# Grouping ScalarE's exponentials and ReLUs in twos from the fourth segment on, in a graph attention layer

## The chip, the cores and the metric

The kernel runs on one Trainium2 chip, on all 8 of its cores. Each core has its own 1024 of the 8192 rows (items) and all 8192 entities, and the cores don't talk to each other. The metric is the device time of the slowest core in microseconds (us).

## What is computed

One layer of graph attention, with a residual and a layer norm behind it:

```python
Wh = x @ W;  We = ent @ W                       # x, ent: 8192 x 64, W: 64 x 64
scores = (Wh @ a1)[:, None] + (We @ a2)[None, :]  # 8192 x 8192
e = where(scores > 0, scores, 0.2 * scores)
e = where(adj > 0, e, -9e15)
attention = softmax(e, axis=1)
h = attention @ ent + x
x = layernorm(x + elu(h), axis=-1)
```

## The kernel before

A core keeps its scores turned: 128 places of the partitions are entities (127 of them real, one is a guard row), 1024 columns are the core's rows. There are 65 such tiles, in five segments of 2, 10, 12, 17 and 24 tiles, which begin at tiles 0, 2, 12, 24 and 41. A segment has its own guard (a shift that keeps the exponentials in range), found by VectorE from the codes of its tiles; the "fourth segment" of the change begins at tile 24, and the fifth, the last, at tile 41.

The work of one tile k has two forms, which a planner's shares choose (`BY_ACT[k]`):

- **A tile of ScalarE.** ScalarE writes a ReLU of 128 x 1024 into one of three slots of PSUM (`relu`, L412). TensorE adds the masked scores onto it (`score`, L577, two matmuls of 512 columns; the first six tiles of the last segment have two more, L583, for the guard row). ScalarE reads the slot and writes the exponential into a slot of `probs` (`exponential`, L419).
- **A tile of VectorE.** TensorE writes the scores alone into the slot, VectorE turns them into arguments in `probs` (`make_expo`, L826), and ScalarE exponentiates those in place (`exponential`, L422). There is no ReLU. In the last two segments these are tiles 27, 31, 35, 39, 43, 45, 48, 50, 53, 55, 58, 60 and 63.

Two tiles behind (`LAG`), TensorE multiplies the exponentials with the entities (`weigh`, L597, four fp32 matmul instructions per tile in the trace) and sums them in pairs of tiles (`add_up`, L613, eight per pair). For 14 tiles of the last segment (41 to 50 and 55 to 58) GpSimd issues DMAs that add the exponentials up in place of the matmuls (L390, L394).

The three slots of PSUM are given out in the order of a list `USES`: the tiles, and between them a few other uses (`LARGEST`, `BETA`, `SUMS`, `ENT`). A use takes the slot of the use three before it. So the ReLU of a tile waits until the use three places before has been read: by an exponential of ScalarE, or by `make_expo` of VectorE. Each engine works through its own list strictly in order. ScalarE's loop over `USES` does at place u first the exponential of u, and then the ReLU of place u + 3 (`RELU_AHEAD`). Behind tile 25 and tile 42 it evicts the sums of the segment before (L442, L449); at the use `SUMS` it copies the turned sums (`keep_sums`, L453 and L455); and behind tile 49 it exponentiates the small tile `scale` (L490), for which VectorE waits at L887.

TensorE's loop does at tile q: `score(q)`, then `score(q + 1)` at once where q + 1 is a tile of VectorE and the next use, then `weigh(q - 2)` and, at the end of a pair, `add_up`. At the use `SUMS` (between tiles 45 and 46 in the last segment) it turns the evicted sums (L630, L639), and at `ENT` (between 59 and 60) it sums the entities (L540).

Of the kernel before, what the change touches and what calls it, by code (L numbers as in the profile page):

```python
# [33 lines left out]
Z_SLOTS = 3  # L34
RING = 8
RELU_AHEAD = 3
GUARD_STEPS = 4
BETA_AT = 2
EVICT_AT = 1
# [14 lines left out]
def on_act(s):  # L54

    length, share = SEGMENTS[s], 1 - ON_ACT[s]
    return [int((i + 1) * share + 0.001) == int(i * share + 0.001) for i in range(length)]


def build_program(n_rows, n_entities, n_features):  # L60
# [7 lines left out]
    FIRST = [sum(SEGMENTS[:s]) for s in range(S + 1)]  # L68
# [17 lines left out]
    BY_ACT = [a for s in range(S) for a in on_act(s)]  # L86
# [34 lines left out]
    with ExitStack() as ctx:  # L121
# [94 lines left out]
        def scores(slot):  # L216
            return z[:, slot].rearrange("p h n -> p (h n)")
# [63 lines left out]
        def in_part(part):  # L281
            return slice(part * CB, (part + 1) * CB)
# [12 lines left out]
        TILE, S8, LARGEST, BETA, SUMS, ENT = range(6)  # L295
        USES = [(S8, 0), (LARGEST, 0), (BETA, 0)]
# [15 lines left out]
        def wait_slot_free(engine, u):  # L312

            if u >= Z_SLOTS:
# [3 lines left out]
                elif kind == LARGEST:  # L318
                    engine.wait_ge(guard_step, GUARD_STEPS * q + 1)
                elif kind == BETA:  # L320
# [10 lines left out]
        def wait_probs_free(engine, k):  # L331

            before = BEFORE[PAIR[k]]
            if before is not None:
                engine.wait_ge(probs_used, before + 1)
                for q in [q for q in ADDED if PAIR[q] == before]:
                    n = ADDED.index(q)
                    engine.wait_ge(den_added[n % ACCUMULATORS], 16 * (n // ACCUMULATORS + 1))

        @block.sync  # L340
        def _(sp):
            sp.dma_start(w_in, W).then_inc(small_in[0], 16)
            def load_ent(part):
                tiles = slice(T_PARTS[part], T_PARTS[part + 1])
                sp.dma_start(ent_sb[:, tiles], ent[:, tiles]).then_inc(ent_in[part], 16)

            load_ent(0)
            sp.dma_start(x_sb[:], x.rearrange("(p b) f -> p b f", b=RB)).then_inc(x_in, 16)

            for part in range(1, PARTS):  # L350
                sp.wait_ge(adj_in[ENT_AFTER_PIECE[part]], 16)
                load_ent(part)

            for s in WITH_ROW:
                first = FIRST[s] + ROW_TILES[s]
                sp.wait_ge(beta_row_made, s + 1)
                for half in range(HALVES):
                    at = 2 * P // 4 + half * P // 4
                    row = beta_row[at:at + 1, s % 2, :].rearrange("p (o n) -> p o n", o=1)
                    sp.dma_start(mask[GUARD_ROW:GUARD_ROW + 1, first:FIRST[s + 1], half_cols(half)],  # L360
                                 row.broadcast_to([1, FIRST[s + 1] - first, BANK])).then_inc(beta_in[s], 16)
            sp.wait_ge(res_made, 1)
            sp.dma_start(out.rearrange("(p b) f -> p b f", b=RB), res).then_inc(out_done, 16)
            sp.wait_ge(out_done, 16)
# [35 lines left out]
        @block.scalar  # L400
        def _(act):
            def wait_t(k):

                if k < T_TILES[T_PART[k]] + Z_SLOTS:
                    act.wait_ge(t_ready, T_PART[k] + 1)

            def relu(u):

                k = USES[u][1]
                wait_t(k)  # L410
                wait_slot_free(act, u)
                nc.scalar.activation(scores(u % Z_SLOTS), s8_row[:], ACT.Relu, bias=t_8[:, k:k + 1]).then_inc(relu_made, 1)  # L412

            def exponential(k, slot):
                wait_t(k)
                if BY_ACT[k]:
                    act.wait_ge(z_made, k + 1)
                    wait_probs_free(act, k)
                    ins = nc.scalar.activation(probs_of(k), scores(slot), ACT.Exp, bias=t_2[:, k:k + 1])  # L419
                else:  # L420
                    act.wait_ge(expo_made, NTH[k] + 1)
                    ins = nc.scalar.activation(probs_of(k), probs_of(k), ACT.Exp, bias=t_col[:, k:k + 1])  # L422
                ins.then_inc(probs_made, 1)

            def keep_beta_row(s, slot):

                act.wait_ge(beta_spread, s + 1)
                if s == 0:
                    act.wait_ge(setup_pe, 3)
                if s >= 2:  # L430

                    act.wait_ge(z_made, FIRST[s - 2] + ROW_TILES[s - 2])
                    if s - 2 in WITH_ROW:
                        act.wait_ge(beta_in[s - 2], 16 * HALVES)
                nc.scalar.activation(beta_row[P // 2:P, s % 2], z[P // 2:P, slot, 0], ACT.Copy).then_inc(beta_row_made, 1)  # L435

            def evict_acc(s):

                act.wait_ge(weighed, s + 1)
                if s > 0:  # L440
                    act.wait_ge(sums_turned, s)
                nc.scalar.activation(acc_sb[:], acc[:], ACT.Copy).then_inc(acc_evicted, 1)  # L442

            def evict_den(s):

                act.wait_ge(probs_used, PAIR[FIRST[s + 1] - 1] + 1)
                if s > 0:
                    act.wait_ge(sums_turned, s)
                nc.scalar.activation(den_sb[:], acc_den[:], ACT.Copy).then_inc(den_evicted, 1)  # L449

            def keep_sums(s, slot):
                act.wait_ge(sums_turned, s + 1)
                nc.scalar.activation(num_seg[:, s].rearrange("p (h c) f -> p c h f", h=HALVES),  # L453
                                     z[:, slot, 0].rearrange("p (c h f) -> p c h f", c=CB, h=HALVES), ACT.Copy)
                nc.scalar.activation(den_parts[:, s].rearrange("p (c q) -> p c q", c=CB),  # L455
                                     z[:, slot, 1].rearrange("p (c q w) -> p c q w", c=CB, q=4)[:, :, :, 0], ACT.Copy
                                     ).then_inc(sums_kept, 1)

            act.dma_start(a_in[:], a).then_inc(small_in[1], 16)
            nc.scalar.preload_act_table_set("natural_log_exp_and_others")  # L460
            act.wait_ge(dve_consts, 1)
            nc.scalar.activation(act_warm[:], ones[:, 0:1], ACT.Exp)
            act.wait_ge(s8_spread, 1)
            nc.scalar.activation(s8_row[:], scores(0), ACT.Copy).then_inc(s8_kept, 1)  # L464

            act.wait_ge(s8_kept, 1)
            for u in range(RELU_AHEAD):
                if USES[u][0] == TILE and BY_ACT[USES[u][1]]:
                    relu(u)
            for u, (kind, q) in enumerate(USES[:-1]):  # L470
                evicts = kind == TILE and SEG[q] > 0 and q == FIRST[SEG[q]] + EVICT_AT
                if kind == TILE:
                    exponential(q, u % Z_SLOTS)
                elif kind == BETA:
                    keep_beta_row(q, u % Z_SLOTS)
                elif kind == SUMS:
                    keep_sums(q, u % Z_SLOTS)

                if evicts:
                    evict_acc(SEG[q] - 1)  # L480
                if u + RELU_AHEAD < len(USES):
                    next_kind, next_q = USES[u + RELU_AHEAD]
                    if next_kind == TILE and BY_ACT[next_q]:
                        relu(u + RELU_AHEAD)
                if evicts:
                    evict_den(SEG[q] - 1)
                if kind == TILE and q == FIRST[S - 1] + JOIN_AT - 2:

                    act.wait_ge(scale_args, 1)
                    nc.scalar.activation(scale[:], scale[:], ACT.Exp).then_inc(scale_made, 1)  # L490
            evict_den(S - 1)
            evict_acc(S - 1)
            for part in range(2):
                act.wait_ge(h_made, part + 1)
                nc.scalar.activation(e_h[:, in_part(part)], h[:, in_part(part)], ACT.Exp).then_inc(elu_made, 1)
            act.wait_ge(var_made, 1)
            nc.scalar.activation(stat[:, 1, :], stat[:, 0, :], ACT.Ln).then_inc(log_made, 1)
            act.wait_ge(log_made, 1)
            nc.scalar.activation(stat[:, 1, :], stat[:, 1, :], ACT.Exp, scale=-0.5).then_inc(rstd_made, 1)
# [184 lines left out]
        def _(dve):  # L684
# [109 lines left out]
            def make_guard(s):  # L794

                def then(ins):
                    ins.then_inc(guard_step, 1)
                    steps[0] += 1
                    dve.wait_ge(guard_step, s * GUARD_STEPS + steps[0])
                steps = [0]  # L800
# [224 lines left out]
```

## Time and profile before

| | before |
|---|---|
| median of 3 runs | 201.76 us (201.74 to 201.88) |
| the profiled execution's own time | 200.64 us |
| its slowest core's span | 199.1 us |
| spans of the 8 cores | 196.7 to 199.1 us |
| TensorE busy in the span | 151.5 us (76%) |
| ScalarE busy | 136.0 us (68%) |
| VectorE busy | 129.9 us (65%) |
| GpSimd busy | 32.8 us (16%) |

All rows below are of core 1, the slowest of the profiled execution. Times count from the start of its span. A row of the timeline gives the start, the duration, the engine, the line of the kernel, the instruction with its output and input, and how many instructions are merged in it; behind it in brackets stands the idle time just before, if the engine waited, and what ended the wait. In the rows L412 is a ReLU, L419 the exponential of a ScalarE tile, L422 that of a VectorE tile, L826 VectorE's work on a tile, L577 the scores and L597 the product with the entities. Which tile a row belongs to is counted from the program's order. Successive instructions of an engine overlap a little in the rows, so the step from start to start is what an instruction costs its queue, and not its duration.

### The profile page before, as it was taken

The numbers are of one execution on the slowest core, as the hardware profiler recorded it, in microseconds if no ns is written. First come the engines' busy times: TensorE is split into PE (matmuls) and PEld (weight loads), VectorE is DVE, ScalarE is ACT, GpSimd is POOL, SyncE is SP. The second block draws the span as 40 slices with busy tenths as digits, with TensorE's granted clock in tenths as the row PEclk, the third lists the DMA queues.
The fourth block names the chain that finished last, engine by engine and source line by source line (L and its number), as shares of the span: only waits on it lengthen the run. The fifth ranks groups of instructions, "written<-read, shape, count | busy, mean of one in ns | idle before, by whom it ended". The sixth has DMA issues, their size and how long they took to land.

```text
span 199.1 us, 2870 instructions; the slowest of 8 cores (196.7 to 199.1 us)
## 1 busy us (share of the span) xinstructions
PE 151.5 (76%) x785; PEld 39.2 (20%) x785; DVE 129.9 (65%) x255; ACT 136.0 (68%) x144; POOL 32.8 (16%) x51
## 2 busy tenths in 40 slices
PE   1405340289997699969999999899999989999700
PEld 0104100211312122312213212221133212222200
DVE  3296679648997897978948695731224494760494
ACT  2003124278897988767999998779899999994210
POOL 7940000000000000000000000000587733600000
PEclk9999999999999999999999999999999999999975
DMA  4999999999999999999999500000579994990001
GB/s 61 200 168 174 163 173 229 222 175 174 184 165 180 173 164 179 178 177 166 186 169 175 106 0 0 0 2 11 211 194 188 195 199 87 193 208 5 3 0 54
DMA packets 5738, 27.34 MB, mean 137 GB/s; under 512 B 892, under 2 KB 986, under 8 KB 4442
## 3 DMA queue, kind: packets, MB, share of 16 engines
q0 software_dynamic: 4752, 24.38, 68.2%
q1 hardware_dynamic: 826, 2.77, 5.6%
q8 instruction: 7, 0.11, 0.2%
q14 instruction: 9, 0.07, 0.2%
q10 hardware_dynamic: 144, 0.00, 0.0%
HBM read 36.49 MB, written 0.26 MB: 185 GB/s over the span
## 4 chain that ended last, share of the span: by engine, by line
PE 45%; DMA 21%; DVE 18%; issue 10%; ACT 2%; POOL 2%; DVEq 1%; another core or an unknown queue 0%; ACTq 0%; POOLq 0%
DMA mask<-adj 21%; PE acc L597 20%; PE z L577 11%; PE acc_den L613 8%; DVE largest L784 4%; DVE mask L768 3%; POOL mask L383 2%; DVE t_raw L716 2%; DVE largest L712 2%; PE z L583 1%; ACT probs L419 1%; DVE largest L792 1%; PE z L549 1%; PE z L630 1%; PE acc_den L623 1%
## 5 line engine op out<-in xcount | busy, mean ns | idle before, releaser
L412 ACT ACTIVATE z<-s_row,t 128x1024 f32<-128x1024 f32 x48 | 53.5, 1114 | 9.1 <-DVE t_max L804 6.0
L597 PE MATMUL acc<-probs,ent_sb 128*64 128x512 f32 x204 | 54.7, 624 | 0.2 <-ACT probs L422 0.2
L419 ACT ACTIVATE probs<-z,t 128x1024 f32<-128x1024 f32 x39 | 42.9, 1108 | 10.0 <-PE z L577 5.8
L577 PE MATMUL z<-mask,score_weights 128*128 128x512 bf16 x130 | 39.4, 396 | 4.4 <-ACT beta_row L435 3.8
L768 DVE TENSOR_SCALAR mask<-mask,w_col 128x1024 bf16<-128x1024 bf16 x65 | 28.9, 481 | 10.1 <-DMA mask<-adj 9.6
L784 DVE TENSOR_TENSOR largest<-largest,mask 128x2048 bf16<-128x2048 bf16 (+1 forms) x24 | 28.7, 1197 | 0.7 <-DVE mask L768 0.5
L613 PE MATMUL acc_den<-probs,ones 128*1 128x512 f32 x188 | 25.8, 591 | 0.0
L826 DVE SCALAR_TENSOR_TENSOR probs<-s_row,t_neg,z 128x1024 f32<-128x1024 f32 x12 | 15.3, 1278 | 15.0 <-PE z L577 15.0
L390 POOL DMA_DIRECT2D mask<-mask x3 | 1.7, 556 | 129.2 <-ACT mask L419 127.8
L422 ACT ACTIVATE probs<-probs,t_col 128x1024 f32<-128x1024 f32 x12 | 13.7, 1145 | 6.5 <-DVE probs L826 6.5
L577 PEld LDWEIGHTS z<-mask,score_weights 128*128 128x128 bf16 x130 | 8.7, 98 | 42.2 <-issue 40.0
L597 PEld LDWEIGHTS acc<-probs,ent_sb 128*64 128x64 f32 x204 | 10.7, 136 | 22.2 <-issue 22.2
L549 PE MATMUL z<-ident_bf,largest 128*128 128x128 bf16 x40 | 3.8, 254 | 14.3 <-DVE largest L792 14.3
L597 PE MATMUL acc<-mask,ent_sb 128*64 128x512 f32 x56 | 14.4, 612 | 0.1
L826 DVE SCALAR_TENSOR_TENSOR mask<-s_row,t_neg,z 128x1024 f32<-128x1024 f32 x5 | 6.4, 1279 | 11.1 <-PE z L583 8.3
L379 POOL TENSOR_TENSOR largest<-largest,ent_sb 128x320 f32<-128x320 f32 x11 | 12.8, 1163 | 0.0
L464 ACT ACTIVATE s_row<-z 128x1024 f32<-128x1024 f32 x1 | 1.0, 1025 | 14.8 <-PE z L533 14.8
L383 POOL DMA_DIRECT2D mask<-adj x19 | 10.2, 630 | 0.3 <-issue 0.3
L419 ACT ACTIVATE mask<-z,t 128x1024 f32<-128x1024 f32 x9 | 9.9, 1101 | 0.3 <-PE z L583 0.3
L804 DVE TENSOR_REDUCE t_max<-z 128x8 f32<-128x1024 f32 x5 | 6.1, 1225 | 5.1 <-PE z L549 5.1
L394 POOL DMA_DIRECT2D mask<-mask x7 | 6.6, 949 | 8.9 <-ACT mask L422 6.3
L583 PE MATMUL z<-beta_row,ones_bf 1*128 1x512 bf16 x36 | 7.6, 421 | 0.0
(116 smaller groups left out, 118.1 us busy)
## 6 DMA issues: line engine op xcount, KB each, us to landing
mask<-adj POOLq DMA_DIRECT2D x8, 1280.0 KB, 76.2
mask<-mask POOLq DMA_DIRECT2D x10, 512.0 KB, 4.9
mask<-adj POOLq DMA_DIRECT2D x4, 768.0 KB, 35.7
mask<-probs POOLq DMA_DIRECT2D x4, 512.0 KB, 7.4
mask<-adj POOLq DMA_DIRECT2D x3, 512.0 KB, 25.5
ent_sb<-ent SPq DMA_DIRECT2D x1, 1312.0 KB, 15.3
mask<-adj POOLq DMA_DIRECT2D x1, 1024.0 KB, 76.4
ent_sb<-ent SPq DMA_DIRECT2D x1, 768.0 KB, 7.6
```

Source lines behind the costliest of these rows:

```text
L379: nc.gpsimd.tensor_tensor(ent_parts, before, ent_sb[:, k:k + CHUNK, :], ALU.add).then_inc(ent_added, 1)
L383: pool.dma_start(mask[:, at:end, :], adj[c, :, i:i + end - at, :]).then_inc(adj_in[q], 16)
L412: nc.scalar.activation(scores(u % Z_SLOTS), s8_row[:], ACT.Relu, bias=t_8[:, k:k + 1]).then_inc(relu_made, 1)
L419: ins = nc.scalar.activation(probs_of(k), scores(slot), ACT.Exp, bias=t_2[:, k:k + 1])
L422: ins = nc.scalar.activation(probs_of(k), probs_of(k), ACT.Exp, bias=t_col[:, k:k + 1])
L577: mm = pe.matmul(z[:, slot, half], score_weights[:], mask[:, k, half_cols(half)], start=not BY_ACT[k], stop=True, skip_group_check=True)
L583: mm = pe.matmul(z[:, slot, half], ones_bf[at:at + 1, :], beta_row[at:at + 1, s % 2, :], start=False, stop=True, skip_group_check=True)
L597: mm = pe.matmul(acc[half * F:(half + 1) * F, :], ent_sb[:, k, :], probs_of(k)[:, half_cols(half)], start=(k == FIRST[s]), stop=(k == FIRS ...
L613: mm = pe.matmul(acc_den[at:at + 1, :], ones[:, 0:1], probs_of(q)[:, half_cols(half)], start=(PAIR[q] == FIRST_ADDED_UP[s]), stop=True, sk ...
L768: nc.vector.tensor_scalar(mask[:, k, :], mask[:, k, :], 0.0, w_col[:, k:k + 1], ALU.is_gt, ALU.mult).then_inc(code_made, 1)
L784: nc.vector.tensor_tensor(to, before, mask[:, first:last + 1], ALU.max).then_inc(largest_made, 1)
L826: nc.vector.scalar_tensor_tensor(out=probs_of(k), in0=s8_row[:], scalar=t_neg8[:, k:k + 1], in1=scores(Z_OF[k]), op0=ALU.max, op1=ALU.add) ...
```

## The change

From the fourth segment on, ScalarE's list is put in another order. Where place u is a tile of ScalarE at or behind `FIRST[3]` = 24, the next use is the next tile, and no ReLU is outstanding from before, the ReLU of u + 3 is left for the next place, which then does its own exponential first and then the ReLUs of u + 3 and u + 4. No instruction is added or removed, and the lists of the other engines stay as they are.

```diff
+FIRST_TWO = 3
...
+            next_relu = RELU_AHEAD
+
+            def relus_until(u):
+
+                nonlocal next_relu
+                for r in range(next_relu, min(u, len(USES) - 1) + 1):
+                    if USES[r][0] == TILE and BY_ACT[USES[r][1]]:
+                        relu(r)
+                next_relu = max(next_relu, u + 1)
+
...
+                two = kind == TILE and USES[u + 1] == (TILE, q + 1) and BY_ACT[q] and q >= FIRST[FIRST_TWO] \
+                    and next_relu == u + RELU_AHEAD
                 if evicts:
                     evict_acc(SEG[q] - 1)
-                if u + RELU_AHEAD < len(USES):
-                    next_kind, next_q = USES[u + RELU_AHEAD]
-                    if next_kind == TILE and BY_ACT[next_q]:
-                        relu(u + RELU_AHEAD)
+                if not two:
+                    relus_until(u + RELU_AHEAD)
```

The order that this gives differs from the one before in these places only. E is an exponential of a ScalarE tile, e that of a VectorE tile, R a ReLU:

```
        before                                   after
29..33  E29 R32 E30 R33 e31                      E29 E30 R32 R33 e31
44..47  E44 R46 e45 R47 sums E46                 E44 e45 R46 R47 sums E46
46..49  E46 R49 E47 e48                          E46 E47 R49 e48
49..52  E49 R52 scale e50 E51                    E49 scale e50 R52 E51
51..54  E51 R54 E52 e53                          E51 E52 R54 e53
54..57  E54 R57 e55 E56                          E54 e55 R57 E56
56..59  E56 R59 E57 e58                          E56 E57 R59 e58
61..64  E61 R64 E62 e63                          E61 E62 R64 e63
```

## Rows read from the trace of the kernel before

**Rows 1.** The page, part 4: the chain that ended last, by engine.
```profile
PE 45%; DMA 21%; DVE 18%; issue 10%; ACT 2%; POOL 2%; DVEq 1%; another core or an unknown queue 0%; ACTq 0%; POOLq 0%
```

**Rows 2.** Busy time by window: window, length, PE, PEld, DVE, ACT, POOL, clock, DMA.
```profile
144.00:156.00 12.00, 12.00 (x56) 3.79 (x56) 3.84 (x3) 11.68 (x13) 9.90 (x12) 1.00 0.86 185
156.00:162.00 6.00, 5.21 (x22) 1.23 (x20) 4.67 (x8) 5.54 (x7) 3.90 (x5) 1.00 1.06 199
```

**Rows 3.** Timeline of ScalarE, ReLU of tile 46 to the exponential of tile 48.
```profile
145.25 1.12 ACT L412 ACTIVATE z<-s_row,t 128x1024 f32<-128x1024 f32 x1
146.31 1.14 ACT L422 ACTIVATE mask<-mask,t_col 128x1024 f32<-128x1024 f32 x1
147.35 1.10 ACT L412 ACTIVATE z<-s_row,t 128x1024 f32<-128x1024 f32 x1
...
148.94 1.11 ACT L419 ACTIVATE mask<-z,t 128x1024 f32<-128x1024 f32 x1
150.14 1.12 ACT L412 ACTIVATE z<-s_row,t 128x1024 f32<-128x1024 f32 x1
151.19 1.10 ACT L419 ACTIVATE probs<-z,t 128x1024 f32<-128x1024 f32 x1
152.19 1.14 ACT L422 ACTIVATE probs<-probs,t_col 128x1024 f32<-128x1024 f32 x1
```

**Rows 4.** Timeline of TensorE in segment four: scores of tiles 30 and 31, then 32.
```profile
112.22 1.04 PE L577 MATMUL z<-mask,score_weights 128*128 128x512 bf16 x4
...
116.03 0.60 PE L577 MATMUL z<-mask,score_weights 128*128 128x512 bf16 x2
```

**Rows 5.** Timeline around tile 38: TensorE's scores, then ScalarE's exponential.
```profile
129.41 0.60 PE L577 MATMUL z<-mask,score_weights 128*128 128x512 bf16 x2
...
130.17 1.11 ACT L419 ACTIVATE probs<-z,t 128x1024 f32<-128x1024 f32 x1 [1.40 <-PE z L577]
```

**Rows 6.** Timeline of VectorE: its work on tiles 45 and 53.
```profile
144.92 1.28 DVE L826 SCALAR_TENSOR_TENSOR mask<-s_row,t_neg,z 128x1024 f32<-128x1024 f32 x1 [3.54 <-PE z L583]
...
160.02 1.27 DVE L826 SCALAR_TENSOR_TENSOR probs<-s_row,t_neg,z 128x1024 f32<-128x1024 f32 x1
```

**Rows 7.** Timeline of ScalarE: ReLU of 52, scale, exponential of 53.
```profile
155.46 1.12 ACT L412 ACTIVATE z<-s_row,t 128x1024 f32<-128x1024 f32 x1
156.51 0.22 ACT L490 ACTIVATE scale<-scale 128x40 f32<-128x40 f32 x1
...
161.38 1.15 ACT L422 ACTIVATE probs<-probs,t_col 128x1024 f32<-128x1024 f32 x1 [0.37 <-DVE probs L826]
```

**Rows 8.** Timeline of TensorE: scores of 46 to 64, with one product (155.59).
```profile
147.53 0.59 PE L577 MATMUL z<-mask,score_weights 128*128 128x512 bf16 x2
...
149.39 1.04 PE L577 MATMUL z<-mask,score_weights 128*128 128x512 bf16 x4
...
152.22 1.04 PE L577 MATMUL z<-mask,score_weights 128*128 128x512 bf16 x4
...
155.59 1.08 PE L597 MATMUL acc<-probs,ent_sb 128*64 128x512 f32 x4
156.72 1.02 PE L577 MATMUL z<-mask,score_weights 128*128 128x512 bf16 x4
...
160.13 0.59 PE L577 MATMUL z<-mask,score_weights 128*128 128x512 bf16 x2
161.16 0.59 PE L577 MATMUL z<-mask,score_weights 128*128 128x512 bf16 x2 [0.44 <-ACT probs L419]
...
167.19 1.04 PE L577 MATMUL z<-mask,score_weights 128*128 128x512 bf16 x4
...
170.02 0.60 PE L577 MATMUL z<-mask,score_weights 128*128 128x512 bf16 x2
...
175.61 1.04 PE L577 MATMUL z<-mask,score_weights 128*128 128x512 bf16 x4
...
179.57 0.60 PE L577 MATMUL z<-mask,score_weights 128*128 128x512 bf16 x2
```

## The prediction

> **What bounds the kernel now.** I read the page first. Its chain that ended last lies on TensorE for 45% of the span and on ScalarE for 2% [rows 1], so a shorter ScalarE is worth little by itself, and only what reaches TensorE's queue counts. Then the busy time by windows, for the stretch in which the order changes: from 144 to 156 us TensorE is busy for all of 12.00 us while ScalarE has 11.68; from 156 to 162 us TensorE has 5.21 of 6.00 and ScalarE 5.54 [rows 2]. So TensorE sets the pace, with ScalarE just behind it, and for six microseconds ScalarE sets it. Last the timelines of ScalarE, VectorE and TensorE side by side, where I assigned each row to its tile and walked the new order through. The granted clock is 1.00 in both windows, the higher level (2.4 GHz), so TensorE's durations are carried over as they are.
>
> **What an order costs on ScalarE.** From start to start: an exponential and the ReLU that takes the slot it has just read, 1.20 us (148.94 to 150.14); a ReLU and whatever follows, 1.05 us (150.14 to 151.19); two exponentials, 1.00 us (151.19 to 152.19); an exponential and a ReLU that doesn't need it, 1.04 us (146.31 to 147.35, behind tile 45, whose slot VectorE had freed) [rows 3]. Before, E R E R takes 1.20 + 1.05 + 1.20 + 1.05 = 4.50 us. In the new order, E E R R takes 1.00 + 1.04 + 1.05 + 1.05 = 4.14 us. No row shows two ReLUs in a row that wait for nothing; I take the 1.05 us that a ReLU costs ahead of every other instruction, with 1.04 and 1.20 us as ends, the nearest being the steps just named. So ScalarE saves about 0.36 us where a full group of four forms. Where only one ReLU is there, E R E e becomes E E R e, 3.25 to 3.09 us (0.16), and E R e becomes E e R, 0.16 to 0.20 us. That is what the change gives. Its price is that each ReLU that was moved comes one exponential later, so TensorE can begin its scores only later, and that an exponential moved forward can be too early for its input.
>
> The rule that speaks against even this saving is in the Trainium skill, page Advanced Engine Details and Errata, section The Read-Write Bubble: on ScalarE and VectorE the memory latency shows between any two instructions, as they aren't pipelined across instructions. By that the step is the same whether the ReLU depends on the exponential or not, and grouping saves nothing there. The rows show 1.20 us in the one case and 1.04 us in the other, so I go by the rows. What the rule would make of the time is the second rival below.
>
> **Tiles 29 to 33.** The scores of tiles 30 and 31 begin at 112.22 us, those of 30 are there some 0.60 us later (the length of two such matmuls) [rows 4], and an exponential starts 0.16 us after the scores for which it waits (E38: 129.41 + 0.60 = 130.01, then 130.17 [rows 5]); so E30 starts near 112.98 instead of following E29 at once, R32 at 114.02 and R33 at 115.07, done at 116.2. TensorE takes up tile 32 at 116.03 [rows 4], and R32 is done by 115.1; before tile 33 TensorE still has these scores and a product to do. Nothing reaches TensorE: 0. If that cover were gone the loss would be at most the one exponential, 1.0 us.
>
> **Tile 45, the first term.** In the new order e45 stands ahead of R46. Its input is VectorE's work on tile 45, which runs from 144.92 to 146.20 and which itself waited for TensorE's scores [rows 6]. ScalarE starts 0.09 us after VectorE is done (160.02 + 1.27 = 161.29, then 161.38) [rows 6, 7], so e45 starts at 146.29, the 146.31 of before [rows 3]. R46, which filled this gap from 145.25 on, is now done behind e45: it starts at 146.29 + 1.04 = 147.33 and ends at 148.45. TensorE starts the scores 0.14 us after a ReLU for which it waits (155.46 + 1.12 = 156.58, then 156.72) [rows 7, 8], so the scores of tile 46 start at 148.59 instead of 147.53 [rows 8]: +1.06 us. Behind this wait on TensorE stand the products of tile 44 and all that follows, and they can't be brought forward, as its list is in order. Behind e45's wait on ScalarE stand R46, R47, the copies of the sums and E46, which starts at 149.97 instead of 148.94.
>
> **Tiles 46 to 49, the second term.** With 1.06 us, tiles 47 and 48 are scored from 149.39 + 1.06 = 150.45 on. E47 starts at 150.45 + 0.60 + 0.16 = 151.21. R49 follows 1.04 us later, at 152.25 (before 150.14), ends at 153.37 and lets TensorE go on at 153.51. TensorE would be free for it at 152.22 + 1.06 = 153.28 [rows 8]. So +0.23 us, together +1.29.
>
> **Tiles 49 to 55, a term that cancels.** e48 starts at 153.30, R51 at 154.34, E49 at 155.39, the scale at 156.39, e50 at 156.52 (0.13 us behind the small scale), R52 at 157.56, done at 158.68. TensorE scores tile 52 at 158.82, though it is free from 155.59 + 1.01 + 1.29 = 157.89 on: late by 2.10 us against 156.72. E51 starts at 158.61, E52 at 159.61, R54 at 160.65, and tile 54 is scored at 161.91, 1.78 us late against 160.13. But before, TensorE stood a second time here: tile 55 needs the slot that E52 reads, and came only at 161.16 with 0.44 us of idle ahead [rows 8]. Now E52 is done long before, and tile 55 follows tile 54 by 0.54 us, at 162.45: +1.29 us again. So the 0.8 us that TensorE lost to ScalarE in this window before [rows 2] are the place where the shorter ScalarE pays, and they pay for this stretch's own later ReLUs and for nothing more. VectorE's work on tile 53 stays at 160.0, as the scale comes 0.1 us earlier and its input later. The DMAs that GpSimd issues wait for the exponentials of tiles 41 to 50 and 55 to 58, which move by no more than TensorE does.
>
> **Tiles 56 to 59, the third term.** The same figure as for tile 49: E57 now stands ahead of R59 and needs scores that start at 167.19 + 1.29 = 168.48. E57 starts at 169.24, R59 at 170.28, done at 171.40, TensorE at 171.54; TensorE would be free at 170.02 + 1.29 = 171.31 [rows 8]. +0.23 us, together +1.52. (TensorE's work from tile 57 to tile 59 is 170.02 - 167.19 = 2.83 us; the way over ScalarE is 0.60 + 0.16 + 1.04 + 1.12 + 0.14 = 3.06 us.)
>
> **Tiles 54 to 57 and 61 to 64.** R57 waits for one exponential more and is done at about 167.0, with tile 57 scored at 168.48: 0. E62 needs scores from 175.61 + 1.52 on and starts at 177.89, R64 is done at 180.05, and tile 64 comes at 179.57 + 1.52 = 181.09 [rows 8]: 0. Behind tile 64 nothing has changed, and the tail moves with TensorE.
>
> **The sum.** 1.06 + 0.23 + 0.23 = +1.5 us. On the profiled execution's own time, 200.64 us (its span of 199.1 and 1.5 around it), this is 202.1 us; it lies 1.1 us below the median of the runs, and I set the same 1.5 us on the median: 201.76 + 1.5 = 203.3 us. The least that the terms allow is the first alone, 1.06 us, with two savings of 0.16 us off the stalls behind it: +0.7. The most has the 1.20 us step at every moved ReLU, and 0.4 us for what the walk reads wrong: +2.4.
>
> **The rivals.**
>
> *The wait of tile 45 is given back.* TensorE lost 0.8 us to ScalarE between 156 and 162 us [rows 2]. If ScalarE arrived there early enough, thanks to the savings of 0.2 to 0.36 us at each place, these stalls would go and take most of the 1.06 us with them: +0.3 us, 202.0. For it speaks that ScalarE is the later engine there. Against it speaks that ScalarE itself enters the stretch 1.1 us late (e48 at 153.30 instead of 152.19), and that R52 now has e50 ahead of it.
>
> *The step after an exponential doesn't shrink.* If the ReLU costs 1.20 us also where it doesn't need the last exponential, the three places at which R49, R54 and R59 follow a pair cost 0.16 us more each: +1.5 + 0.5 = +2.0 us, 203.8. For it: all steps of 1.04 us in the rows are behind a VectorE tile's exponential, which reads SBUF and not PSUM [rows 3]. Against: the two instructions take the same time otherwise. The rule of the Trainium skill named above (Advanced Engine Details and Errata, The Read-Write Bubble) would lead here.
>
> *Faster.* The mechanism is ScalarE's saving at tiles 49 to 55, where TensorE waits for it. If e45 didn't wait, ScalarE would reach tile 49 earlier by 0.20 us from tile 44 and 0.16 us from tile 46, and TensorE's stalls of 0.8 us would shrink by that and by the 0.16 us of the pair 51 and 52: -0.5 us, 201.3. It decides itself at e45: VectorE would have to be done by about 145.0, just ahead of the 145.25 at which R46 started [rows 3], and its row ends at 146.20, after 3.54 us in which it already stood ready for TensorE's scores [rows 6].
>
> *The change doesn't do what it says.* Of eight places only two get two ReLUs in a row, the others one, as VectorE's tiles have none. This is in the walk and is no case of its own.
>
> **How the numbers follow.** The forecast of +1.5 us has 0.75. The rival with the longer step has 0.14. The wait given back has 0.07, most of it within 0.2% (0.4 us, about what a measurement of this kernel can tell from no change). Faster has 0.04. Slower by over 0.2%: 0.75 + 0.14 + 0.01 = 0.90; within 0.2%: 0.06; faster by over 0.2%: 0.04. The range reaches from +0.7 to +2.4 us, 202.5 to 204.2 us, and holds the forecast with its bounds and the rival of +2.0; what it leaves out is the two rivals below it and misreadings beyond the bounds.
>
> **What would show it.** In the timeline of the changed kernel ScalarE waits about 1.1 us for VectorE ahead of the exponential of tile 45, and TensorE waits about 1 us ahead of the scores of tile 46, right behind the turned sums, with a ReLU (L412) as its releaser. TensorE stands about 0.2 us ahead of tiles 49 and 59, 0.9 us ahead of tile 52, and not at all ahead of tile 55. Up to tile 45 the two traces agree. In the steps of ScalarE, the ReLU behind a pair of exponentials starts 1.04 us after the second (or 1.20, for the second rival). I would be wrong if tile 46 were scored in time, or if the stalls that follow it were smaller than those of before by as much as it is late.

## The result, and the profile after

The changed kernel takes 203.29 us (median of 4 runs, 202.59 to 203.59), the kernel before 201.81 us (201.74 to 201.88): a ratio of 1.0068 with a 95% interval of 1.0039 to 1.0097, so 1.5 us slower. Five more rounds on one chip gave 203.15 us against 201.67 us, 1.0068 (1.0049 to 1.0087).

The slowest core of the profiled execution is core 1 again, with a span of 201.0 us. From its page, busy time and the chain by engine (the latter answers to [rows 1]):

```profile
PE 154.0 (77%) x785; PEld 39.5 (20%) x785; DVE 129.4 (64%) x255; ACT 135.9 (68%) x144; POOL 32.8 (16%) x51
...
PE 53%; DVE 15%; DMA 13%; issue 11%; ACT 5%; DVEq 1%; SPq 1%; ACTq 0%; POOL 0%; POOLq 0%
```

No engine has more instructions than before, and ScalarE is as busy as it was. In the chain, ScalarE's part has grown from 2% to 5% and TensorE's from 45% to 53%, while that of DMA fell from 21% to 13%. The windows of the same work as in [rows 2] (window, length, PE, PEld, DVE, ACT, POOL, clock, DMA):

```profile
144.50:156.50 12.00, 10.97 (x52) 3.50 (x52) 3.82 (x3) 10.64 (x12) 8.91 (x12) 1.00 0.80 174
```

TensorE was busy for all of 12.00 us there, and now has 1.03 us of idle. The clock is at its higher level as before.

The timeline of ScalarE from the exponential of tile 44 to that of tile 48 (it answers to [rows 3]; lines have moved: L413 is the ReLU, L420 and L423 the exponentials of a ScalarE and a VectorE tile):

```profile
144.60 1.12 ACT L420 ACTIVATE mask<-z,t 128x1024 f32<-128x1024 f32 x1 [0.30 <-PE z L594]
146.85 1.15 ACT L423 ACTIVATE mask<-mask,t_col 128x1024 f32<-128x1024 f32 x1 [1.14 <-DVE mask L837]
147.91 2.14 ACT L413 ACTIVATE z<-s_row,t 128x1024 f32<-128x1024 f32 x2
...
150.53 1.11 ACT L420 ACTIVATE mask<-z,t 128x1024 f32<-128x1024 f32 x1
151.77 1.12 ACT L420 ACTIVATE probs<-z,t 128x1024 f32<-128x1024 f32 x1
152.78 1.11 ACT L413 ACTIVATE z<-s_row,t 128x1024 f32<-128x1024 f32 x1
153.82 1.14 ACT L423 ACTIVATE probs<-probs,t_col 128x1024 f32<-128x1024 f32 x1
```

ScalarE waits 1.14 us for VectorE ahead of the exponential of tile 45, and only then does the ReLUs of tiles 46 and 47. The timeline of TensorE, the scores of tiles 45 to 64 (it answers to [rows 8]):

```profile
144.43 0.61 PE L588 MATMUL z<-mask,score_weights 128*128 128x512 bf16 x2
...
149.16 0.59 PE L588 MATMUL z<-mask,score_weights 128*128 128x512 bf16 x2 [0.91 <-ACT z L413]
...
154.04 1.02 PE L588 MATMUL z<-mask,score_weights 128*128 128x512 bf16 x4
...
159.32 1.02 PE L588 MATMUL z<-mask,score_weights 128*128 128x512 bf16 x4 [0.84 <-ACT z L413]
...
162.37 1.02 PE L588 MATMUL z<-mask,score_weights 128*128 128x512 bf16 x4 [0.16 <-ACT z L413]
...
168.83 1.04 PE L588 MATMUL z<-mask,score_weights 128*128 128x512 bf16 x4
...
171.97 0.59 PE L588 MATMUL z<-mask,score_weights 128*128 128x512 bf16 x2 [0.23 <-ACT z L413]
...
181.50 0.60 PE L588 MATMUL z<-mask,score_weights 128*128 128x512 bf16 x2
```

The scores of tile 45 started at 143.88 us before, and start 0.55 us later here. This core's clock was lower for a while near 72 us, long before the first changed instruction:

```profile
68.00:72.00 4.00, 2.56 (x9) 0.55 (x10) 4.00 (x8) 3.40 (x4) 0.00 (x0) 0.84 1.01 164
72.00:76.00 4.00, 4.00 (x18) 0.62 (x16) 4.00 (x7) 2.18 (x3) 0.00 (x0) 0.73 0.99 169
```

The granted clock is 0.84 and then 0.73 in these two windows, a part of each at the lower level of 1.2 GHz; in the profiled execution of before it was 1.00 in both on every core. TensorE had been busy for 3.60 us of the four ahead of them and was busy for 2.56 us of the first. What made the clock fall isn't shown: core 3 was busy for only 2.33 us of the same window and kept 1.00. The stages ahead of the change also differ without such a fall: the cores of before come to TensorE's turn of the third segment's sums between 106.43 and 108.79 us. And the device time of one kernel spreads by 1 us and more (the kernel before took 200.83 to 202.17 us in its runs beside the five rounds).

So I measure the changed work by a stretch of its own: from the start of TensorE's turn of the denominators between tiles 45 and 46 to the start of its last one, behind tile 64. Before and after, core 1:

```profile
146.60 0.66 PE L630 MATMUL z<-ident,den_sb 128*128 128x128 f32 x4
...
185.66 0.66 PE L630 MATMUL z<-ident,den_sb 128*128 128x128 f32 x4
```

```profile
147.16 0.66 PE L641 MATMUL z<-ident,den_sb 128*128 128x128 f32 x4
...
187.59 0.66 PE L641 MATMUL z<-ident,den_sb 128*128 128x128 f32 x4
```

That is 39.06 us before and 40.43 us after. Over all eight cores it is 39.05 to 39.07 us before and 40.41 to 40.44 us after, so 1.35 us is the change's and is known to a few hundredths. The stretch ahead of it, from the same turn of the third segment's sums (in the fourth segment) to this one, is 37.81 or 37.82 us on every core of both kernels: the group at tile 29 costs and saves TensorE nothing.

### The profile page after: what moved, and what is told of

It is laid out like the page before. It is cut to its first block, busy times and chain, and to the rows that moved or that the text cites. A ratio compares the mean times of both kernels' runs of the same rounds, so it can differ in the third digit from the quotient of the medians.

```text
span 201.0 us, 2870 instructions; the slowest of 8 cores (198.8 to 201.0 us)
## 1 busy us (share of the span) xinstructions
PE 154.0 (77%) x785; PEld 39.5 (20%) x785; DVE 129.4 (64%) x255; ACT 135.9 (68%) x144; POOL 32.8 (16%) x51
## 4 chain that ended last, share of the span: by engine, by line
PE 53%; DVE 15%; DMA 13%; issue 11%; ACT 5%; DVEq 1%; SPq 1%; ACTq 0%; POOL 0%; POOLq 0%
PE acc L608 21%; PE z L588 13%; PE acc_den L624 10%; DMA mask<-probs 7%; DMA x_sb<-x 5%; DVE largest L795 4%; PE z L594 3%; DVE mask L779 2%; PE z L560 2%; DVE largest L803 2%; ACT probs L420 2%; ACT z L413 2%; DVE t_max L815 1%; PE z L568 1%; ACT beta_row L436 1%
## 5 line engine op out<-in xcount | busy, mean ns | idle before, releaser
L413 ACT ACTIVATE z<-s_row,t 128x1024 f32<-128x1024 f32 x48 | 53.4, 1116 | 8.4 <-DVE t_max L815 6.0
L608 PE MATMUL acc<-probs,ent_sb 128*64 128x512 f32 x204 | 56.3, 642 | 0.0
L420 ACT ACTIVATE probs<-z,t 128x1024 f32<-128x1024 f32 x39 | 42.9, 1111 | 12.3 <-PE z L588 6.4
L423 ACT ACTIVATE probs<-probs,t_col 128x1024 f32<-128x1024 f32 x12 | 13.8, 1150 | 4.9 <-DVE probs L837 4.6
L420 ACT ACTIVATE mask<-z,t 128x1024 f32<-128x1024 f32 x9 | 9.9, 1108 | 1.4 <-DMA mask<-probs 1.1
L594 PE MATMUL z<-beta_row,ones_bf 1*128 1x512 bf16 x36 | 8.1, 445 | 0.0
```

Source lines behind the costliest of these rows:

```text
L594: mm = pe.matmul(z[:, slot, half], ones_bf[at:at + 1, :], beta_row[at:at + 1, s % 2, :], start=False, stop=True, skip_group_check=True)
L608: mm = pe.matmul(acc[half * F:(half + 1) * F, :], ent_sb[:, k, :], probs_of(k)[:, half_cols(half)], start=(k == FIRST[s]), stop=(k == FIRS ...
```

## The experiments

All but the last two change only the condition of a group in the changed kernel, or nothing. The stretch is given for all eight cores, the time with its ratio to the kernel before.

| run | groups at | stretch, us | against 39.06 | time, us | ratio (95%) |
|---|---|---|---|---|---|
| the change | 29, 44, 46, 49, 51, 54, 56, 61 | 40.41 to 40.44 | +1.35 | 203.15 | 1.0068 (1.0049 to 1.0087) |
| without 44 | the other seven | 39.34 to 39.37 | +0.29 | 201.92 | 1.0007 (0.9991 to 1.0023) |
| 44 alone | 44 | 40.10 to 40.12 on three cores, 40.94 to 41.01 on five | +1.04, +1.89 | 202.78 | 1.0057 (1.0035 to 1.0080) |
| 29 alone | 29 | 39.05 to 39.08 | 0.00 | 201.75 | 0.9993 (0.9971 to 1.0015) |
| late ReLUs | 46, 51, 56 | 39.55 to 39.57, one core 40.50 | +0.50 | 201.96 | 1.0028 (1.0003 to 1.0052) |
| early exponentials | 49, 54 | 38.85 to 38.88 | -0.20 | 201.41 | 1.0000 (0.9979 to 1.0022) |
| 44, sums first | 44 | 40.08 to 40.12 | +1.03 | 203.07 | 1.0089 (1.0056 to 1.0121) |
| meant to beat both | 49, 54 | 38.72 to 38.75 | -0.33 | 201.40 | 0.9991 (0.9972 to 1.0010) |

**The change again**, beside the others.

> The changed kernel as it is, beside the others on the same chip. Theory of the walk: +1.4 us (ratio 1.007). TensorE waits near 0.9 us ahead of the scores of tile 46, 0.8 us ahead of tile 52 and 0.2 us ahead of tile 59, each for a ReLU. A rival, that the +1.5 us seen first is mostly a difference from execution to execution in the stages before tile 24, would give another time here, and less than +0.7 us between the scores of tile 45 and those of tile 64.

The stretch is the one of the first profile again, in another execution. TensorE's waits between the two turns (engine, line, what it waited for: us in total, times, longest) are:

```profile
PE z L588 <- ACT z L413: 2.1, 4, 0.9
```

Four waits for a ReLU, where before there were two waits, both for exponentials:

```profile
PE z L577 <- ACT probs L419: 0.4, 1, 0.4
PE acc L597 <- ACT probs L422: 0.2, 1, 0.2
```

The rival of mere variation falls: what varies lies ahead of the turn in the fourth segment.

**Without the group at tile 44.**

```diff
-                two = kind == TILE and USES[u + 1] == (TILE, q + 1) and BY_ACT[q] and q >= FIRST[FIRST_TWO] \
+                two = kind == TILE and USES[u + 1] == (TILE, q + 1) and BY_ACT[q] and q >= FIRST[FIRST_TWO] and q != 44 \
```

> All groups of the change but the one at tile 44, so that the ReLU of tile 46 stands ahead of the exponential of tile 45 again. Theory (the early exponential of tile 45 waits for VectorE and makes tile 46 late): the first term of 1.06 us goes, and with it most of the loss; worked out from the rows with a step of 1.00 us from an exponential to a free ReLU, +0.3 us is left, from tiles 46, 51 and 56. Rival (the loss is the sum of all ReLUs that come one exponential later, wherever they stand): seven of the eight places are left, so some 7/8 of the loss, +1.2 us.

One of eight groups carries 1.06 of the 1.35 us. The rival, a price for each late ReLU wherever it stands, wanted 1.2 us for the other seven, and they cost 0.29. The remaining waits:

```profile
PE z L588 <- ACT z L413: 1.2, 3, 0.8
```

That is the change's list without its first wait of 0.9 us.

**Tile 44 alone.**

```diff
-                two = kind == TILE and USES[u + 1] == (TILE, q + 1) and BY_ACT[q] and q >= FIRST[FIRST_TWO] \
+                two = kind == TILE and USES[u + 1] == (TILE, q + 1) and BY_ACT[q] and q == 44 \
```

> The group at tile 44 alone. Theory: +1.0 us, with the scores of tile 46 late by 1.06 us and nothing given back behind it. Rival (ScalarE is the later engine only from 156 to 162 us, and what is lost ahead of it is given back there): TensorE's 0.8 us of stalls around tiles 52 to 55 go, and at most +0.3 us is left. Rival of the sum of late ReLUs: +0.2 us, one place of eight.

Three cores gave 1.04 to 1.06 us, as the theory had it, and nothing is given back. Five cores gave 1.88 to 1.95 us, which no theory had. The timeline of core 0, one of the five, around VectorE's work on tile 53:

```profile
157.82 0.87 POOL L395 DMA_DIRECT2D mask<-probs  x1 [0.85 <-ACT probs L420]
158.04 2.10 DVE L906 TENSOR_TENSOR mask<-mask,scale 128x512 f32<-128x512 f32 x1
158.43 1.15 POOL L380 TENSOR_TENSOR largest<-largest,ent_sb 128x320 f32<-128x320 f32 x1
...
160.07 1.27 DVE L837 SCALAR_TENSOR_TENSOR probs<-s_row,t_neg,z 128x1024 f32<-128x1024 f32 x1
...
161.43 1.15 ACT L423 ACTIVATE probs<-probs,t_col 128x1024 f32<-128x1024 f32 x1 [1.54 <-DVE probs L837]
```

And that of core 1, one of the three:

```profile
161.38 0.69 DVE L906 TENSOR_TENSOR mask<-mask,scale 128x512 f32<-128x512 f32 x1
161.88 1.16 POOL L380 TENSOR_TENSOR largest<-largest,ent_sb 128x320 f32<-128x320 f32 x1
```

On core 0 a multiplication of VectorE takes 2.10 us instead of 0.69, ends 0.56 us after a sum of GpSimd, and makes tile 53 late: ScalarE waits 1.54 us for it. On core 1 the same sum starts 0.50 instead of 0.39 us after the multiplication, and nothing is lost. It is so on all eight: 0.37 to 0.45 us on the five cores with the longer stretch, 0.50 or 0.51 us on the three others.

**Tile 44 alone, with GpSimd's sums first.** This run was made to test that reading.

```diff
+            for k in ent_tiles_left:
+                sum_tiles(k)
             for n, k in enumerate(ADDED):
...
-                if ent_tiles_left:
-                    sum_tiles(ent_tiles_left.pop(0))
-            for k in ent_tiles_left:
-                sum_tiles(k)
```

> The group at tile 44 alone, and GpSimd's twelve sums of the entities (L380) done before the additions by DMA, in time in which GpSimd was idle. In the run of the group alone, the stretch from the turned sums to the last turn of the denominators was 40.10 us on three cores and 40.94 to 41.01 us on five (before: 39.06). On the slow ones one of VectorE's multiplications (L906) took 2.10 us instead of 0.69, beside one of those sums, and its work on tile 53 came late. Theory (the two block each other): here no L906 takes over 0.9 us, and the stretch is 40.1 us on all eight cores. Rival (it is the DMAs that GpSimd issues, or chance): both lengths are there again.

All eight cores have 40.08 to 40.12 us, and the multiplication, L904 here, takes its 0.69 us on each (core 0):

```profile
159.12 0.69 DVE L904 TENSOR_TENSOR mask<-mask,scale 128x512 f32<-128x512 f32 x1
```

With the sums gone from beside VectorE's work, the second length is gone. The group's own price is 1.04 us, and the other 0.85 us was a collision that the delay set up on some cores. The sums now run from 129.55 to 142.1 us on that core, and the stretch ahead of the turned sums stays at 37.81 or 37.82 us, so nothing waits for them there. The device time doesn't show the gain (a ratio of 1.0089 against 1.0057): the two intervals overlap, and the stages ahead differ by more.

**The fourth segment alone.**

```diff
-                two = kind == TILE and USES[u + 1] == (TILE, q + 1) and BY_ACT[q] and q >= FIRST[FIRST_TWO] \
+                two = kind == TILE and USES[u + 1] == (TILE, q + 1) and BY_ACT[q] and FIRST[3] <= q < FIRST[4] \
```

> The change in the fourth segment alone (the one group at tile 29, the only one with two exponentials and two ReLUs that all wait for nothing else). Theory: 0.0 us, as the ReLU of tile 32 is still ready before TensorE comes to it. Rival (a full group shortens ScalarE by 0.36 us and this reaches the end): -0.3 us.

Nothing moves, in its own stretch (37.81 or 37.82 us on all cores) or behind it. This is the one place with the full pattern of the change, but ScalarE doesn't save its 0.36 us even here. The exponentials of tiles 29 and 31, before and in this run (core 1), with that of tile 30 between them in this run:

```profile
111.34 1.12 ACT L419 ACTIVATE probs<-z,t 128x1024 f32<-128x1024 f32 x1
...
115.85 1.13 ACT L422 ACTIVATE probs<-probs,t_col 128x1024 f32<-128x1024 f32 x1
```

```profile
112.14 1.12 ACT L420 ACTIVATE probs<-z,t 128x1024 f32<-128x1024 f32 x1
113.74 1.11 ACT L420 ACTIVATE probs<-z,t 128x1024 f32<-128x1024 f32 x1 [0.49 <-PE z L588]
...
116.84 1.14 ACT L423 ACTIVATE probs<-probs,t_col 128x1024 f32<-128x1024 f32 x1
```

The exponential of tile 30, brought forward, waits 0.49 us for its scores, and that of tile 31 starts 4.70 us behind tile 29's instead of 4.51. The 0.19 us end in ScalarE's next wait for VectorE, ahead of tile 35, which falls from 0.41 to 0.17 us. So the run shows that this group costs nothing; what a saving of 0.36 us would be worth it doesn't show.

**Late ReLUs: 46, 51 and 56 alone.**

```diff
-                two = kind == TILE and USES[u + 1] == (TILE, q + 1) and BY_ACT[q] and q >= FIRST[FIRST_TWO] \
+                two = kind == TILE and USES[u + 1] == (TILE, q + 1) and BY_ACT[q] and q in (46, 51, 56) \
```

> Only the groups at tiles 46, 51 and 56: those in which a ReLU comes one exponential of a ScalarE tile later, and TensorE needs it soon. Theory: +0.5 us in the stretch from the turned sums to the last turn of the denominators (39.06 us before). Rival (ScalarE's savings of 0.16 us a place count, since it is the later engine): -0.3 us.

+0.50 us on seven cores, as the theory had it. The eighth, with 40.50 us, has the collision again: one multiplication of 2.14 us, begun 0.42 us ahead of GpSimd's sum.

```profile
159.00 2.14 DVE L906 TENSOR_TENSOR mask<-mask,scale 128x512 f32<-128x512 f32 x1
...
159.42 1.15 POOL L380 TENSOR_TENSOR largest<-largest,ent_sb 128x320 f32<-128x320 f32 x1
```

**Early exponentials: 49 and 54 alone.**

```diff
-                two = kind == TILE and USES[u + 1] == (TILE, q + 1) and BY_ACT[q] and q >= FIRST[FIRST_TWO] \
+                two = kind == TILE and USES[u + 1] == (TILE, q + 1) and BY_ACT[q] and q in (49, 54) \
```

> Only the groups at tiles 49 and 54, in which the exponential of a VectorE tile comes ahead of the ReLU and has its input ready. Theory: E49, scale, e50, R52 has the ReLU of tile 52 as early as before (its step behind E49 falls from 1.20 to 1.00 us and the scale comes 1 us earlier), which spares TensorE 0.15 us: 38.9 us in the stretch against 39.06. Rival (a late ReLU always costs): +0.2 us or more.

The stretch is 0.20 us shorter than before, near the 0.15 expected, but not for the reason that the expectation gives. The ReLU of tile 52 isn't as early as before; its scores start 11.10 instead of 10.12 us behind the turned sums (core 1), as TensorE waits a full microsecond for it:

```profile
157.87 1.02 PE L588 MATMUL z<-mask,score_weights 128*128 128x512 bf16 x4 [1.02 <-ACT z L413]
```

It is then TensorE's only wait for ScalarE between the two turns. The two of before, 0.4 and 0.2 us, are gone, and so are the shorter gaps around them: TensorE comes to tile 57 0.18 us earlier than before (20.41 against 20.59 us behind the turned sums). In the time this can't be seen.

The stretches add up. Tile 44 alone costs 1.04 us, the late ReLUs 0.50, and the early exponentials give back 0.20: together 1.34 of the 1.35 us, which leaves nothing for 29 and 61. The last two terms make 0.30 us, and the run without 44 had 0.29.

**A version meant to beat both.** The edit to GpSimd's sums shown above, the groups at 49 and 54, and the exponential of the scale in an idle moment of ScalarE:

```diff
-                if kind == TILE and q == FIRST[S - 1] + JOIN_AT - 2:
+                if kind == TILE and q == FIRST[S - 1] + 2:
```

> A version meant to beat both: groups at tiles 49 and 54 only, the exponential of the scale moved from behind tile 49 to behind tile 43, where ScalarE waits for TensorE anyway and its arguments are long made, and GpSimd's sums of the entities ahead of its additions. Theory: the scale's 0.13 us leave ScalarE's late stretch and VectorE isn't late for tile 53 any more: -0.28 us in the stretch (38.8 us), and about -0.3 us in the time (ratio 0.9986). Rival (what TensorE gains there it loses at its next wait for ScalarE): 0.0 us.

The stretch is 38.73 us, 0.33 us shorter than before and 1.68 us shorter than after the change, and TensorE has one wait left in it. In the time it beats the changed kernel (a ratio of 0.9991 against 1.0068, with intervals that don't touch), but not the kernel before, as its interval reaches to 1.0010. That it is faster than before is shown for the stretch and open for the whole.

## Why the prediction was right, and where a term was off

The time was forecast at 203.3 us and measured at 203.29 us. By steps, from core 1, with the 0.55 us that it was late at tile 45 taken off:

| TensorE's scores of tile | forecast | measured | from the starts |
|---|---|---|---|
| 46 | +1.06 | +1.08 | 149.16 - 147.53 - 0.55 |
| 49 | +1.29 | +1.27 | 154.04 - 152.22 - 0.55 |
| 52 | +2.10 | +2.05 | 159.32 - 156.72 - 0.55 |
| 54 | +1.78 | +1.69 | 162.37 - 160.13 - 0.55 |
| 57 | +1.29 | +1.09 | 168.83 - 167.19 - 0.55 |
| 59 | +1.52 | +1.40 | 171.97 - 170.02 - 0.55 |
| 64 | +1.52 | +1.38 | 181.50 - 179.57 - 0.55 |

*What bounds the kernel.* Right: what counts is when TensorE gets its input. The groups at 46, 51 and 56 save ScalarE 0.16 us each by the steps of the prediction, and yet cost 0.50 us, as a ReLU came late to TensorE.

*Tile 45, 1.06 us.* Right in mechanism and size. ScalarE's wait was 1.14 us, and taking the group out took 1.06 us out of the stretch.

*Tiles 46 to 49, 0.23 us.* Right: 1.27 - 1.08 = 0.19.

*Tiles 49 to 55, forecast as cancelling.* Here a term was mis-sized. TensorE came out of it with +1.09 and not +1.29 us, so the stretch gave back 0.18 us. I had taken 1.04 us for the step from an exponential to a ReLU that doesn't need it, from a ReLU behind a VectorE tile's exponential. Behind a ScalarE tile's exponential the rows show 1.01 us (151.77 to 152.78), and for the exponential of tile 52, 0.99 us:

```profile
159.11 2.10 ACT L420 ACTIVATE probs<-z,t 128x1024 f32<-128x1024 f32 x2
161.10 1.12 ACT L413 ACTIVATE z<-s_row,t 128x1024 f32<-128x1024 f32 x1
```

The second of the two starts near 160.11 (the length of 2.10 less one exponential of 1.10), and the ReLU at 161.10. These two steps, 0.03 and 0.05 us shorter than taken, are nearly all of the 0.09 us by which tile 54 came earlier than forecast (+1.69 against +1.78). The other 0.11 us are TensorE's own. The forecast lets tile 55 follow tile 54 by 0.54 us and the product behind it by another 0.52, 1.06 us in all. But where the scores of two tiles stand back to back, in one row of four matmuls, the product follows 0.95 us behind their start (162.37 to 163.32). The products behind tile 55, before and after:

```profile
161.68 1.08 PE L597 MATMUL acc<-probs,ent_sb 128*64 128x512 f32 x4
```

```profile
163.32 1.08 PE L608 MATMUL acc<-probs,ent_sb 128*64 128x512 f32 x4
```

That is 163.32 - 161.68 - 0.55 = +1.09 us, the value of tile 57.

A smaller reading was off too: VectorE's work on tile 53 was said to stay at 160.0 and starts at 160.94, 0.39 us late once the 0.55 us are taken off. The last section shows why. It held ScalarE up by 0.16 us (the exponential of tile 53 starts at 162.31 and not 1.05 us behind the ReLU at 161.10), and TensorE by nothing.

*Tiles 56 to 59, forecast at 0.23 us.* Mis-sized the other way, 1.40 - 1.09 = 0.31 us. The exponential of tile 57 started not 0.16 but 0.27 us after the end of its scores (168.83 + 0.60 = 169.43, then 169.70), and the trace names a DMA as its last releaser:

```profile
169.70 1.12 ACT L420 ACTIVATE mask<-z,t 128x1024 f32<-128x1024 f32 x1 [1.11 <-DMA mask<-probs]
```

A late DMA isn't the reason: on core 4 the trace names TensorE, with the same 0.27 us (166.50 + 0.60 = 167.10, then 167.37):

```profile
167.37 1.11 ACT L420 ACTIVATE mask<-z,t 128x1024 f32<-128x1024 f32 x1 [1.13 <-PE z L588]
```

The instruction waits for more counters than that of tile 38, those of the additions by DMA among them. Whether this is what the 0.11 us are for wasn't tried. The step behind it, 1.01 us (169.70 to 170.71) instead of 1.04, takes 0.03 us off again, which leaves the 0.08 us between 0.31 and 0.23.

*The places at 29, 54 and 61.* Forecast at nothing. The first has its own run. The other two show no wait of TensorE in the changed kernel.

*The rivals.* The wait of tile 45 isn't given back: alone, it costs 1.04 us. The longer step after an exponential falls by the rows above, 0.99 to 1.01 us against 1.20 us for a ReLU into the slot just read. Two instructions that don't depend on each other start 0.99 to 1.05 us apart with lengths of 1.10 to 1.14 us, so they overlap, and only the dependent pair has its 0.2 us more. The Trainium skill (Advanced Engine Details and Errata, The Read-Write Bubble) puts the latency between any two instructions of the engine; these rows show it between dependent ones only, and the rows decide. The faster rival's saving at tiles 49 to 55 is real, but it was worth 0.20 us in the run with 49 and 54 alone. Nor was it the exponential of tile 45 alone that kept it from counting: without the group at 44 the stretch is still 0.29 us longer than before, as the late ReLUs at 46, 51 and 56 outweigh it.

The agreement of the median to a hundredth is luck in part: the terms alone give +1.35 us where +1.5 was forecast, and the device time spreads by more than the difference.

## What to carry to other kernels

Grouping instructions of one engine to save its turnarounds moves each result that another engine waits for; ask of every moved instruction who is next in line for it, and walk two or three tiles of the in-order lists with start-to-start steps from the trace. An instruction brought forward is early only if its input is: the row of its producer tells this before the edit is made, and here one place of eight cost 1.06 of 1.35 us. Where the device time spreads by 1 us, measure a stretch between two fixed instructions on all cores, which here resolved 0.03 us.

## What the runs showed of the hardware that I had not expected

A multiplication of VectorE with two inputs in SBUF (128x512, fp32) took 2.09 to 2.16 us instead of 0.69 us when GpSimd's sum of 1.15 us started 0.37 to 0.45 us after it (six cores of two runs), and 0.69 us when it started 0.47 to 0.54 us after it (the ten other cores). It ended about 0.56 us after the sum, about the length of its own work, as if it had been held until then. The Trainium skill, page SBUF — State Buffer, section SBUF: two separate sides, says that GpSimd and such an operation of VectorE share a pair of ports as an exclusive lock, and that the loser blocks fully. The run with the sums elsewhere agrees (0.69 us on all cores). The sentence of the Trainium skill there that whoever starts first gets the pair isn't borne out by the recorded starts here, where VectorE's record begins first and VectorE is held.

Such a collision is set up or avoided by less than 0.1 us of timing, so the same program has it on some cores and not on others. Neither the kernel before nor the changed one showed the long form in this multiplication, but both have it in small steps ahead of it, each beside a sum of GpSimd. Before, core 1:

```profile
156.91 1.51 DVE L887 TENSOR_TENSOR den_seg<-den_parts 128x32 f32<-128x32 f32 x1 [2.19 <-ACT scale L490]
157.18 1.15 POOL L379 TENSOR_TENSOR largest<-largest,ent_sb 128x320 f32<-128x320 f32 x1
158.52 0.19 DVE L888 TENSOR_TENSOR den_seg<-den_seg,scale 128x32 f32<-128x32 f32 x1
```

After, core 1:

```profile
157.30 0.61 DVE L898 TENSOR_TENSOR den_seg<-den_parts 128x32 f32<-128x32 f32 x1 [0.78 <-ACT scale L501]
158.02 1.62 DVE L899 TENSOR_TENSOR den_seg<-den_seg,scale 128x32 f32<-128x32 f32 x1
158.44 1.14 POOL L380 TENSOR_TENSOR largest<-largest,ent_sb 128x320 f32<-128x320 f32 x1
```

The same two steps take 1.51 and 0.19 us before, 0.61 and 1.62 us after, and the long one ends 0.06 to 0.09 us behind the sum each time. Together the two take 0.53 us more after the change, which is what made VectorE late for tile 53. Milder forms are in the next two multiplications, which take 1.28 or 1.29 us together before, 1.41 to 1.46 us after the change and 1.93 to 1.98 us without the group at 44, on all cores and each time with a sum running when they start.
